# Re-placing TensorE's filler products in a fused attention and expert-lookup kernel: 470 products at 114 places for 356 at 47

## The chip, the cores and the metric

The kernel runs on one core of one Trainium2 chip. The metric is the device time of one launch in microseconds (us). Three runs of the kernel before were timed; their median is the time that the change is compared with.

## The reference

The reference patches 32 images of 3x64x64 (16x16 patches, a product with `w` and a bias), puts 77 text rows behind the 16 patch rows of each image, and passes the 93 positions through an attention block and a feed-forward block, each behind a layer norm and with a residual.

```
h = h + attn(layernorm(h))     # 8 heads of 64; q, k = elu(.)+1; state += v k^T; out = state q
h = h + ffn(layernorm(h))
```

The attention is linear and causal; its scan runs along the 32 images, with the positions as its batch, and its output goes through `Wo`, a residual and a layer norm of its own. The feed-forward block looks experts up by a product key: for each of 8 heads the query is normed, each half is scored against 64 keys, the 16 best of each half are kept, their 256 sums are cut to the 16 best, and a softmax over these weighs experts that are read at index `ix0 + ix1` from `expert_down` and `expert_up`:

```
inner = einsum('bsd,bshkd->bshk', hidden, down[fi]); out = einsum('bshk,bshko->bso', gelu(inner) * w, up[fi])
```

## The kernel before, in words

The rows are cut into 24 tiles of 128 (4 positions of 32 images), and each tile goes through some 40 small stages on five engines. There is no scheduler: the whole program is written as one list of stages for each engine, and semaphores, one for each kind of stage, order the engines against each other. Stages of many tiles are interleaved. The lists are written out singly for the first tiles and for the last; in between stands a loop `for i in range(12, 24)` (line 721 for TensorE), the same on each engine, whose pass `i` holds the attention of tile `i`, the key scores of tiles `i-2` and `i-3`, and the expert part of tiles `i-5` to `i-8`.

TensorE (the function under `@block.tensor`) does every product and every transposition. Those that matter here, by the line of their product: `hnT_ps` L340 (transposes the normed input of a tile), `qk_ps` L346 (queries and keys), `v_ps` L353, `at_ps` L359 and L363 (attention scores), `ot_ps` L372, `attn_ps` L379 and L381 (output product of the attention), `hn2T_ps` L387, `qc_ps` L392 and L394, `var_ps` L402, `vTa_ps` L409, `vTb_ps` L415, `scores_ps` L423 (key scores, tile `wide`), `norms_ps` L430 and L432, `inner_ps` L438 and L440, `kt1` L452, `kt2` L461 and L462, `kt3` L467, `hist1` and `hist2` L474 (32 small products for each half), `out_ps` L493 and L495. VectorE takes what comes from them: `ln2s` L1591 (layer-norm statistics of `attn_ps`), `topa` L1642 (first 8 of the best, from the scores that ScalarE copied at L993), `flo` L1625, and the long searches L1647 to L1662. `one_hot` ends with the product `wh` at L1765, once for each tile; its start is used below as the mark of a period. ScalarE empties PSUM (`yn` L951, `outc` L1071, `vsq` L981, `hn2T` L964, `hs` L1048); GpSimd forms `qks` L2161 and `gated` L2239.

A filler is a product that computes nothing that is used. It multiplies the bf16 identity with the mask into a PSUM bank that is free at that time, 128x512, and each `warm(n, bank, prior)` issues `n` of them:

```
def warm(n, bank, *prior):
    empty(pe, prior)
    for _ in range(n):
        mm(bank, ident_bf[:], mask_bf[:].rearrange("p c i -> p (c i)"), start=True, stop=True)
```

`empty(pe, prior)` waits until the stage that last read the bank is done, so a filler call can itself wait: `"gelu", i - 8` means that `gelu` of tile `i-8` has read the bank `fourth`. In its 356 fillers the kernel has 64 ahead of the loop, 7 in each of 12 passes of it (84), and 208 behind it. TensorE works its list in order, so a filler that is still running, or still waiting, holds up the stage behind it.

Of the kernel before, what the change touches and what calls it, by code (L numbers as in the profile page):

```python
# [69 lines left out]
def build(nc, xT, txt, identity, causal, centre, ind8, ind4, headmask, chunksel, tok_wT, tok_b, wqkT, wvT, woT, gamma,  # L70
          beta, ffn_wq, ffn_bq, ln_g, ln_b, keys, downT, up, groupsel, grouplow, out):
    with ExitStack() as ctx:
# [188 lines left out]
        def _(pe):  # L261
            mm = nc.tensor.matmul
# [65 lines left out]
            def conv1():  # L328
                conv_tile(1)
# [180 lines left out]
            at_ps(0, "pos", 0)  # L510
            warm(4, small[:].rearrange("p a b -> p (a b)"), "hnT", 0)
            ot_ps(0, "v", 0)
            pe.wait_ge(S["ld_wo"], 16)
            attn_ps(0, "hnT", 0)
# [9 lines left out]
            hn2T_ps(0, "hnT", 1)  # L524
            conv1()
            pe.wait_ge(S["bclT"], 1)
            pe.wait_ge(S["cselc"], 1)
# [15 lines left out]
            hnT_ps(2, "yn", 1)  # L543
            warm(4, fifth[:], "bclT", 0)
            qk_ps(2, "scores", 0)
# [24 lines left out]
            ot_ps(3, "sq", 2)  # L570
            vTa_ps(2, "vsq", 1)
            attn_ps(3, "sigma", 2)
            vTb_ps(2)
            scores_ps(2, "at", 3)
            hnT_ps(4, "yn", 3)
            warm(5, fifth[:], "bclT", 0)
            qk_ps(4, "scores", 2)
            hn2T_ps(3, "hnT", 4)
            v_ps(4, "ot", 3)
# [18 lines left out]
            kt1(1, "ktA3", 0)  # L598
            qk_ps(5, "scores", 3)
            kt2(1)  # L600
            inner_ps(1, "vsq", 3)
# [6 lines left out]
            at_ps(5, "pos", 5)  # L608
            warm(6, hist[:, 0, :], "hs2", 0)
            ot_ps(5, "v", 5)  # L610
            hist1(1, "hs2", 0)
            qc_ps(4, "ot", 5)
            hist2(1, "hs1", 1)
            var_ps(4, "ngm", 3)
            inner_ps(2, "gelu", 1)
            attn_ps(5, "sigma", 4)
            warm(6, fifth[:], "ktA3", 1)
            vTa_ps(4, "gelu", 2)
# [5 lines left out]
            kt1(2, "ktA3", 1)  # L624
            v_ps(6, "sq", 4)
            hn2T_ps(5, "ngm", 4)
            kt2(2)
# [15 lines left out]
            inner_ps(3, "vsq", 5)  # L643
            norms_ps(5, "outc", 1)
# [18 lines left out]
            hn2T_ps(7, "hnT", 8)  # L663
            warm(4, hist[:, 0, :], "hs2", 2)
            norms_ps(6, "hn2T", 7)
# [8 lines left out]
            kt3(4)  # L674
            attn_ps(8, "sigma", 7)
            hist1(3, "hs2", 2)
            scores_ps(7, "at", 8)
            hnT_ps(9, "yn", 8)
            hist2(3, "hs1", 3)
            qk_ps(9, "scores", 7)  # L680
            norms_ps(7, "hnT", 9)
            warm(11, mid[:], "ot", 8)
            hist1(4, "hs2", 3)
# [62 lines left out]
            inner_ps(17, "gelu", 16)  # L746
            warm(4, mid[:], "ot", 23)
            hn2T_ps(22, "yn", 23)
            qc_ps(22, "ot", 23)
            kt3(18)  # L750
            var_ps(22, "hn2T", 22)
            warm(8, wide[:, 0, :], "scores", 21)
            vTa_ps(22, "gelu", 17)
            out_ps(16, "sigma", 22)
            kt1(19, "ktA3", 18)
            vTb_ps(22)
            warm(15, wide[:, 0, :], "scores", 21)
            norms_ps(22, "outc", 16)
# [8 lines left out]
            warm(8, mid[:], "sq", 22)  # L767
            out_ps(17, "ngm", 22)
            kt3(19)
            hn2T_ps(23, "outc", 17)  # L770
            kt1(20, "ktA3", 19)
            warm(4, mid[:], "sq", 22)
            kt2(20)
            qc_ps(23, "sq", 22)
            vTa_ps(23, "gelu", 19)
            kt3(20)
            out_ps(18, "hn2T", 23)
            hist2(19, "hs2", 18)
# [7 lines left out]
            warm(4, fifth[:], "ktA3", 20)  # L786
            hist2(20, "hs1", 19)
# [5 lines left out]
            kt1(21, "ktA3", 20)  # L793
            warm(4, mid[:], "sq", 23)
            kt2(21)
            warm(24, mid[:], "sq", 23)
            kt3(21)
            warm(23, mid[:], "sq", 23)
            kt1(22, "ktA3", 21)
            warm(4, mid[:], "sq", 23)  # L800
            kt2(22)
            warm(10, mid[:], "sq", 23)
            kt3(22)
            warm(5, mid[:], "sq", 23)
            hist2(21, "hs1", 20)
            warm(4, mid[:], "sq", 23)
            hist1(21, "hs2", 21)
            out_ps(20, "outc", 19)
            kt1(23, "ktA3", 22)
            warm(4, mid[:], "sq", 23)  # L810
            kt2(23)
            kt3(23)
            warm(7, mid[:], "sq", 23)
            hist2(22, "hs1", 21)
            inner_ps(22, "gelu", 21)
            hist1(22, "hs2", 22)
            out_ps(21, "outc", 20)
            warm(9, mid[:], "sq", 23)
            inner_ps(23, "gelu", 22)
            warm(6, mid[:], "sq", 23)  # L820
            hist2(23, "hs1", 22)
            warm(4, mid[:], "sq", 23)
            hist1(23, "hs2", 23)
            out_ps(22, "outc", 21)
            warm(13, mid[:], "sq", 23)
            out_ps(23, "outc", 22)
# [1651 lines left out]
```

## Time and profile before

| | us |
|---|---|
| runs of the kernel before, median (lowest, highest) | 726.37 (724.09, 727.25) |
| the profiled execution, its own time | 727.27 |
| its span, first to last instruction | 725.5 |
| TensorE busy | 617.6 (85%) |
| VectorE busy | 643.2 (89%) |
| ScalarE busy | 543.1 (75%) |
| GpSimd busy | 352.4 (49%) |
| mean granted TensorE clock | 0.960 |

The clock is given as a share of 2.4 GHz; 0.5 is the lower of the two levels, 1.2 GHz. The profile calls TensorE's products PE and its weight loads PEld, VectorE DVE, ScalarE ACT and GpSimd POOL. In rows of stages the columns are start, length, engine, line, operation, tiles, shapes, count, and in brackets how long the engine sat idle ahead of them and what ended that. A matmul in fp32 shows as two records, and some records of 512-column products are missing, so that a run of 7 fillers can show as 6; the count of weight loads is complete.

### The profile page before, as it was taken

The numbers are of one execution on the slowest core, as the hardware profiler recorded it, in microseconds if no ns is written. First come the engines' busy times: TensorE is split into PE (matmuls) and PEld (weight loads), VectorE is DVE, ScalarE is ACT, GpSimd is POOL, SyncE is SP. The second block draws the span as 40 slices with busy tenths as digits, with TensorE's granted clock in tenths as the row PEclk, the third lists the DMA queues.
The fourth block names the chain that finished last, engine by engine and source line by source line (L and its number), as shares of the span: only waits on it lengthen the run. The fifth ranks groups of instructions, "written<-read, shape, count | busy, mean of one in ns | idle before, by whom it ended". The sixth has DMA issues, their size and how long they took to land.

```text
span 725.5 us, 19710 instructions
## 1 busy us (share of the span) xinstructions
PE 617.6 (85%) x5499; PEld 475.0 (65%) x5554; DVE 643.2 (89%) x5488; ACT 543.1 (75%) x1021; POOL 352.4 (49%) x566
## 2 busy tenths in 40 slices
PE   4798888798888888888988888988889887988987
PEld 3476766566675766777767777767677675555454
DVE  1617999999999997999999999899999999999962
ACT  4577787797778768978988977888978988546542
POOL 2113266355444746456456554545554565434744
PEclk9899999999999989999999999899999999999999
DMA  7300000000000000000000000000000000000000
GB/s 174 138 1 1 1 2 2 5 1 5 7 2 1 2 2 5 6 1 6 5 2 7 5 2 5 5 2 7 5 2 6 5 5 2 5 8 2 3 6 12
DMA packets 9928, 8.43 MB, mean 12 GB/s; under 512 B 2389, under 2 KB 8762, under 8 KB 9690
## 3 DMA queue, kind: packets, MB, share of 16 engines
q1 hardware_dynamic: 9818, 7.16, 3.8%
q8 instruction: 45, 0.74, 0.4%
q14 instruction: 65, 0.53, 0.2%
HBM read 5.63 MB, written 1.52 MB: 10 GB/s over the span
## 4 chain that ended last, share of the span: by engine, by line
DVE 57%; ACT 16%; PE 16%; issue 6%; POOL 1%; ACTq 0%; DVEq 0%; POOLq 0%
DVE ohlo L1763 10%; DVE rest L1647 8%; DVE idx L1657 7%; DVE idx L1662 6%; DVE top L1642 5%; DVE top L1652 5%; DVE wh L1765 4%; PE wide L423 3%; PE wide L346 2%; DVE crest L1726 2%; DVE clast L1740 2%; DVE ctop L1733 2%; PE mid L394 1%; DVE ctop L1720 1%; DVE ohhi L1759 1%
## 5 line engine op out<-in xcount | busy, mean ns | idle before, releaser
L1763 DVE TENSOR_SCALAR ohlo<-kt 128x256 bf16<-128x256 bf16 x768 | 106.3, 231 | 0.0
L2194 POOL TENSOR_TENSOR cell<-sv 128x32 f32<-128x32 f32 (+3 forms) x240 | 75.0, 353 | 63.7 <-issue 51.0
L2161 POOL TENSOR_TENSOR qks<-negs,poss 128x1024 f32<-128x1024 f32 x24 | 57.0, 2375 | 53.1 <-ACT negs L930 24.7
L1657 DVE FIND_INDEX8 idx<-top,scs 128x8 uint32<-128x64 f32 x384 | 75.6, 218 | 0.1
L1662 DVE FIND_INDEX8 idx<-top,rest 128x8 uint32<-128x64 f32 x384 | 75.7, 219 | 0.0
L1647 DVE MATCH_REPLACE8 rest<-top,scs 128x64 f32<-128x64 f32 x384 | 75.1, 206 | 0.0
L346 PE MATMUL wide<-hnTs,wqk 128*128 128x128 f32 x384 | 56.3, 309 | 1.8 <-ACT hnTs L916 1.3
L346 PEld LDWEIGHTS wide<-hnTs,wqk 128*128 128x128 f32 x384 | 53.7, 224 | 4.0 <-ACT hnTs L916 2.5
L1048 ACT ACTIVATE hs<-hist 128x384 f32<-128x384 f32 x96 | 41.6, 489 | 17.1 <-PE hist L474 17.1
L1642 DVE MAX8 top<-scs 128x8 f32<-128x64 f32 x384 | 52.1, 208 | 2.3 <-ACT scs L993 1.7
L423 PE MATMUL wide<-kbd,vTs 128*128 128x256 f32 x192 | 52.3, 420 | 0.9 <-ACT vTs L977 0.8
L2228 POOL TENSOR_TENSOR gs<-hs 128x512 f32<-128x512 f32 x24 | 31.0, 1290 | 45.0 <-ACT hs L1048 27.2
L474 PEld LDWEIGHTS hist<-wh,ohlo 128*128 128x128 bf16 x1536 | 43.4, 96 | 14.1 <-DVE wh L1765 7.2
L1652 DVE MAX8 top<-rest 128x8 f32<-128x64 f32 x384 | 52.4, 208 | 0.1
L2171 POOL TENSOR_TENSOR hb<-ygs,hb 128x128 f32<-128x128 f32 x24 | 11.0, 456 | 85.3 <-DVE wh L1765 77.6
L474 PE MATMUL hist<-wh,ohlo 128*128 128x48 bf16 x1536 | 46.5, 183 | 6.7 <-DVE wh L1765 4.2
L423 PEld LDWEIGHTS wide<-kbd,vTs 128*128 128x128 f32 x192 | 38.2, 209 | 9.2 <-issue 3.0
L921 ACT ACTIVATE negs<-wide 128x1024 f32<-128x1024 f32 x24 | 24.5, 1020 | 24.5 <-PE wide L346 24.5
L1765 DVE TENSOR_TENSOR wh<-kt,ohhi 128x3072 bf16<-128x3072 bf16 x24 | 42.0, 1748 | 0.0
L268 PE MATMUL mid<-mask_bf,ident_bf 128*128 128x512 bf16 x168 | 40.2, 379 | 0.7
L2166 POOL TENSOR_TENSOR ygs<-yns,gam 128x128 f32<-128x128 f32 x24 | 11.0, 457 | 53.9 <-ACT yns L951 53.8
L1740 DVE MATCH_REPLACE8 clast<-ctop,crest 128x52 f32<-128x52 f32 x192 | 35.2, 196 | 0.0
(197 smaller groups left out, 1839.4 us busy)
## 6 DMA issues: line engine op xcount, KB each, us to landing
hs<-in_xT_dram SPq DMA_DIRECT2D x1, 1536.0 KB
out_dram<-out_sb SPq DMA_DIRECT2D x93, 16.0 KB, 1.5
h_all<-in_txt_dram SPq DMA_DIRECT2D x4, 240.0 KB, 5.0
wqk<-in_wqkT_dram SPq DMA_DIRECT2D x1, 512.0 KB, 3.8
wtok<-in_tok_wT_dram SPq DMA_DIRECT2D x1, 384.0 KB
h_all<-in_txt_dram SPq DMA_DIRECT2D x4, 64.0 KB, 2.2
wv<-in_wvT_dram SPq DMA_DIRECT2D x1, 256.0 KB, 4.0
fwq<-in_ffn_wq_dram SPq DMA_DIRECT2D x1, 256.0 KB
```

The source lines that it names most:

```text
L346: last = mm(wide[:, c // CH, (c % CH) * P:(c % CH + 1) * P], wqk[:, c * P:(c + 1) * P], hnTs[:], start=True, stop=True)
L423: last = mm(wide[:, c // 2, (c % 2) * 256:(c % 2 + 1) * 256], vTs[:, c, :], kbd[:].rearrange("p a b -> p (a b)"), start=True, stop=True)
L474: last = mm(hist[:, g // 8, (g % 8) * 48:(g % 8) * 48 + 48], ohlo[:, c * NGRP + group].rearrange("p l q -> p (l q)"), wh[:].rearrange("p s ...
L1642: last = V.max(top[:, n, 0:8], scs[:, t % 2, n, :])
L1647: last = V.match_replace(rest[:, n, :], top[:, n, 0:8], scs[:, t % 2, n, :], LOW)
L1652: last = V.max(top[:, n, 8:16], rest[:, n, :])
L1657: last = V.max_index(idx[:, n, 0:8], top[:, n, 0:8], scs[:, t % 2, n, :])
L1662: last = V.max_index(idx[:, n, 8:16], top[:, n, 8:16], rest[:, n, :])
L1763: V.tensor_scalar(ohlo[:, :, i, :], lo, i - MIDDLE, None, ALU.is_equal)
L1765: last = V.tensor_tensor(wh[:], k[:, 2:2 + SPLIT].rearrange("p s (o t) -> p s o t", o=1).broadcast_to([P, SPLIT, HI, 2 * P]), ohhi[:].rear ...
L2161: G.tensor_tensor(qks[:].rearrange("p c i -> p (c i)"), negs[:], poss[:], ALU.add).then_inc(S["qk"], 1)
L2194: last = G.tensor_tensor(c[:, :, first:first + rows * cols].rearrange("p m (a b) -> p m a b", a=rows), lists[:, :, 0, a:a + rows].rearrang ...
```

## The change

Only the TensorE list is changed, and in it only calls of `warm`. Where there were 47 places with fillers there are 114, with 470 products in place of 356. 137 of them stand ahead of the loop (64 before), 12 in each pass of the loop (7 before; 144 in all), and 189 behind it (208 before). The other engines' lists stay as they are. The loop:

```diff
                 hist2(i - 7, "hs1", i - 7)
-                warm(7, fourth[:], "gelu", i - 8)
+                warm(9, fourth[:], "gelu", i - 8)
                 hn2T_ps(i - 2, "yn", i - 1)
+                warm(1, fourth[:], "gelu", i - 8)
                 hnT_ps(i, "hn2T", i - 2)
...
                 kt1(i - 5, "ktA3", i - 6)
+                warm(1, wide[:, 0, :], "pos", i)
                 inner_ps(i - 7, "vsq", i - 2)
                 kt2(i - 5)
                 at_ps(i, "pos", i)
                 hist1(i - 6, "hs2", i - 7)
+                warm(1, fourth[:], "gelu", i - 7)
                 norms_ps(i - 2, "outc", i - 8)
                 ot_ps(i, "v", i)
```

Ahead of the loop, two of some forty lines, around tile 2 and around the first pass:

```diff
             v_ps(2, "ot", 1)
+            warm(4, fifth[:], "bclT", 0)
             hn2T_ps(1, "ngm", 0)
...
             vTb_ps(1)
+            warm(5, fifth[:], "bclT", 0)
             attn_ps(2, "sigma", 1)
...
             hist1(5, "hs2", 4)
+            warm(3, fifth[:], "ktA3", 5)
             hnT_ps(11, "yn", 10)
```

Behind the loop some calls grow, some shrink and some go:

```diff
             hist1(18, "hs2", 17)
-            warm(14, mid[:], "sq", 22)
             hist2(18, "hs1", 18)
...
             hist2(19, "hs2", 18)
-            warm(4, wide[:, 0, :], "scores", 22)
             hist1(19, "hs2", 19)
             var_ps(23, "outc", 18)
+            warm(8, wide[:, 0, :], "scores", 22)
             vTb_ps(23)
-            warm(6, fifth[:], "ktA3", 20)
+            warm(8, fifth[:], "ktA3", 20)
             scores_ps(23, "scores", 22)
...
             out_ps(22, "outc", 21)
-            warm(13, mid[:], "sq", 23)
             out_ps(23, "outc", 22)
```

TensorE's list inside one pass of the loop, from the end of the attention of the tile before to the queries of the next, as it was (L268 is a filler):

```order
L379 MATMUL small<-hns,ident 128x128
L381 MATMUL small<-wo,ots 128x128 x4
L467 MATMUL fifth<-kt,minus_bf 128x256
L474 MATMUL hist<-wh,ohlo 128x48 x32
L268 MATMUL fourth<-mask_bf,ident_bf 128x512 x7
L387 MATMUL small<-ident,hn2s 128x128
L340 MATMUL small<-ident,hns 128x128
L392 MATMUL mid<-csel_bf,bclT 128x512
```

and the same place in the changed kernel:

```order
L379 MATMUL small<-hns,ident 128x128
L381 MATMUL small<-wo,ots 128x128 x4
L467 MATMUL fifth<-kt,minus_bf 128x256
L474 MATMUL hist<-wh,ohlo 128x48 x32
L268 MATMUL fourth<-mask_bf,ident_bf 128x512 x9
L387 MATMUL small<-ident,hn2s 128x128
L268 MATMUL fourth<-mask_bf,ident_bf 128x512
L340 MATMUL small<-ident,hns 128x128
L392 MATMUL mid<-csel_bf,bclT 128x512
```

Nothing but the fillers has moved: two more ahead of the transposition L387, one between the two transpositions.

The last products of TensorE's list, as they were:

```order
L474 MATMUL hist<-wh,ohlo 128x48 x32
L268 MATMUL mid<-mask_bf,ident_bf 128x512 x4
L474 MATMUL hist<-wh,ohlo 128x48 x32
L493 MATMUL small<-hb,ident 128x128
L495 MATMUL small<-ups,gated 128x128 x4
L268 MATMUL mid<-mask_bf,ident_bf 128x512 x13
L493 MATMUL small<-hb,ident 128x128
L495 MATMUL small<-ups,gated 128x128 x4
```

and as they are in the changed kernel:

```order
L474 MATMUL hist<-wh,ohlo 128x48 x64
L268 MATMUL mid<-mask_bf,ident_bf 128x512 x3
L493 MATMUL small<-hb,ident 128x128
L495 MATMUL small<-ups,gated 128x128 x4
L493 MATMUL small<-hb,ident 128x128
L495 MATMUL small<-ups,gated 128x128 x4
```

The four fillers between the two halves of `hist` are gone, three stand behind them, and the 13 ahead of the last `out_ps` are gone.

## Rows read from the trace of the kernel before

**Rows 1.** The chain that ended last, shares of the span by engine and line.
```profile
DVE 57%; ACT 16%; PE 16%; issue 6%; POOL 1%; ACTq 0%; DVEq 0%; POOLq 0%
```
**Rows 2.** Stretches: start:end, length, busy and count by engine, clock, DMA, GB/s.
```profile
295.65:589.28 293.63, 258.91 (x2400) 209.47 (x2421) 285.32 (x2487) 248.90 (x463) 159.05 (x253) 0.95 0.02 4
...
259.25:295.65 36.40, 31.92 (x256) 25.71 (x257) 32.08 (x280) 28.00 (x49) 19.90 (x38) 0.86 0.01 3
...
589.28:624.50 35.22, 29.87 (x264) 22.09 (x267) 35.21 (x320) 28.99 (x57) 16.65 (x26) 1.00 0.02 6
```
**Rows 3.** Stretches again: five of the eleven periods from one L1765 to the next.
```profile
295.65:321.57 25.92, 22.23 (x212) 18.20 (x212) 25.90 (x228) 20.98 (x42) 14.43 (x23) 0.93 0.02 4
...
348.21:375.77 27.56, 25.14 (x226) 20.20 (x228) 25.92 (x227) 24.14 (x44) 14.49 (x23) 0.94 0.02 4
375.77:401.69 25.92, 22.47 (x222) 17.93 (x223) 25.90 (x228) 22.82 (x43) 14.45 (x23) 1.00 0.02 5
401.69:427.62 25.93, 22.34 (x212) 18.10 (x213) 25.91 (x227) 21.09 (x42) 14.43 (x23) 0.93 0.02 4
...
454.22:483.72 29.50, 27.06 (x229) 21.74 (x230) 25.98 (x227) 24.50 (x44) 14.49 (x23) 0.88 0.02 4
```
**Rows 4.** PE in order of time, in the period from 454.22.
```profile
464.80 1.98 PE L372 MATMUL mid<-atm,vs 128*64 128x128 f32 x16
466.70 3.78 PE L423 MATMUL wide<-kbd,vTs 128*128 128x256 f32 x8
470.28 0.64 PE L379 MATMUL small<-hns,ident 128*128 128x128 f32 x2
470.70 1.19 PE L381 MATMUL small<-wo,ots 128*128 128x128 f32 x8
```
**Rows 5.** PE in order of time, in the period from 375.77.
```profile
378.29 0.37 PE L438 MATMUL fourth<-glow_bf,gsel_bf 4*128 4x512 bf16 x1 [0.54 <-ACT vsqs L981]
...
383.54 0.35 PE L430 MATMUL small<-ident,vars_ 8*128 8x8 f32 x2 [0.52 <-ACT out_sb L1071]
...
384.81 1.09 PE L372 MATMUL mid<-atm,vs 128*64 128x128 f32 x16
385.84 1.99 PE L423 MATMUL wide<-kbd,vTs 128*128 128x256 f32 x8
...
392.79 0.30 PE L387 MATMUL small<-ident,hn2s 128*128 128x128 f32 x1 [1.19 <-ACT yns L951]
393.54 0.30 PE L340 MATMUL small<-ident,hns 128*128 128x128 f32 x1 [0.46 <-ACT hn2T_r L964]
```
**Rows 6.** DVE in order of time, in the period from 454.22.
```profile
471.93 0.30 DVE L1591 BATCH_NORM_STATS2 stats<-small 128x6 f32<-128x128 f32 x1 [2.79 <-PE small L381]
```
**Rows 7.** Fillers in PE's order of time: at 2.4 GHz, and at 1.2 GHz (655 us).
```profile
618.58 3.18 PE L268 MATMUL wide<-mask_bf,ident_bf 128*128 128x512 bf16 x14 [0.16 <-issue]
...
656.39 2.34 PE L268 MATMUL fifth<-mask_bf,ident_bf 128*128 128x512 bf16 x5 [0.34 <-issue]
```
**Rows 8.** PE in order of time, around 68 us (tile 2).
```profile
68.30 0.79 PE L379 MATMUL small<-hns,ident 128*128 128x128 f32 x2 [1.49 <-ACT ots L942]
68.89 1.91 PE L381 MATMUL small<-wo,ots 128*128 128x128 f32 x8
```
**Rows 9.** Who waited for whom on DVE, 624 to 725 us: total, times, longest.
```profile
DVE top L1642 <- ACT scs L993: 1.0, 1, 1.0
```
**Rows 10.** PE in order of time, behind the loop and at the end.
```profile
630.91 0.96 PE L474 MATMUL hist<-wh,ohlo 128*128 128x48 bf16 x32 [0.45 <-ACT hs L1048]
...
717.60 2.97 PE L268 MATMUL mid<-mask_bf,ident_bf 128*128 128x512 bf16 x12
720.50 0.49 PE L493 MATMUL small<-hb,ident 128*128 128x128 f32 x2
720.83 1.06 PE L495 MATMUL small<-ups,gated 128*128 128x128 f32 x8
```

More of the change, by code:

```diff
@@ L510, in _ @@
             at_ps(0, "pos", 0)
-            warm(4, small[:].rearrange("p a b -> p (a b)"), "hnT", 0)
+            warm(7, small[:].rearrange("p a b -> p (a b)"), "hnT", 0)
             ot_ps(0, "v", 0)
+            warm(2, wide[:, 0, :], "at", 0)
             pe.wait_ge(S["ld_wo"], 16)
@@ L525, in _ @@
             conv1()
+            warm(1, wide[:, 0, :], "pos", 1)
             pe.wait_ge(S["bclT"], 1)
@@ L543, in _ @@
             hnT_ps(2, "yn", 1)
-            warm(4, fifth[:], "bclT", 0)
+            warm(2, fifth[:], "bclT", 0)
             qk_ps(2, "scores", 0)
@@ L571, in _ @@
             vTa_ps(2, "vsq", 1)
+            warm(2, fifth[:], "bclT", 0)
             attn_ps(3, "sigma", 2)
             vTb_ps(2)
+            warm(2, fifth[:], "bclT", 0)
             scores_ps(2, "at", 3)
+            warm(1, fifth[:], "bclT", 0)
             hnT_ps(4, "yn", 3)
-            warm(5, fifth[:], "bclT", 0)
+            warm(3, fifth[:], "bclT", 0)
             qk_ps(4, "scores", 2)
+            warm(2, fifth[:], "bclT", 0)
             hn2T_ps(3, "hnT", 4)
@@ L585, in _ @@
             kt2(0)
+            warm(2, fourth[:], "vsq", 2)
             kt3(0)
@@ L592, in _ @@
             attn_ps(4, "sigma", 3)
+            warm(4, fifth[:], "ktA3", 0)
             pe.wait_ge(S["wgc"], 1)
@@ L599, in _ @@
             qk_ps(5, "scores", 3)
+            warm(5, mid[:], "ot", 4)
             kt2(1)
@@ L608, in _ @@
             at_ps(5, "pos", 5)
-            warm(6, hist[:, 0, :], "hs2", 0)
+            warm(10, hist[:, 0, :], "hs2", 0)
             ot_ps(5, "v", 5)
@@ L613, in _ @@
             hist2(1, "hs1", 1)
+            warm(4, fifth[:], "ktA3", 1)
             var_ps(4, "ngm", 3)
             inner_ps(2, "gelu", 1)
+            warm(2, fifth[:], "ktA3", 1)
             attn_ps(5, "sigma", 4)
-            warm(6, fifth[:], "ktA3", 1)
+            warm(4, fifth[:], "ktA3", 1)
             vTa_ps(4, "gelu", 2)
@@ L625, in _ @@
             v_ps(6, "sq", 4)
+            warm(2, hist[:, 0, :], "hs2", 1)
             hn2T_ps(5, "ngm", 4)
@@ L635, in _ @@
             attn_ps(6, "sigma", 5)
+            warm(4, fifth[:], "ktA3", 2)
             hist1(2, "hs2", 1)
             scores_ps(5, "at", 6)
+            warm(3, fifth[:], "ktA3", 2)
             hnT_ps(7, "yn", 6)
@@ L643, in _ @@
             inner_ps(3, "vsq", 5)
+            warm(3, fifth[:], "ktA3", 2)
             norms_ps(5, "outc", 1)
@@ L649, in _ @@
             hn2T_ps(6, "outc", 2)
+            warm(1, fifth[:], "ktA3", 2)
             qc_ps(6, "ot", 7)
@@ L653, in _ @@
             kt1(3, "ktA3", 2)
+            warm(2, hist[:, 0, :], "hs2", 2)
             vTb_ps(6)
@@ L663, in _ @@
             hn2T_ps(7, "hnT", 8)
-            warm(4, hist[:, 0, :], "hs2", 2)
+            warm(6, hist[:, 0, :], "hs2", 2)
             norms_ps(6, "hn2T", 7)
@@ L675, in _ @@
             attn_ps(8, "sigma", 7)
+            warm(1, wide[:, 0, :], "at", 8)
             hist1(3, "hs2", 2)
             scores_ps(7, "at", 8)
+            warm(2, mid[:], "ot", 8)
             hnT_ps(9, "yn", 8)
             hist2(3, "hs1", 3)
+            warm(1, mid[:], "ot", 8)
             qk_ps(9, "scores", 7)
             norms_ps(7, "hnT", 9)
-            warm(11, mid[:], "ot", 8)
+            warm(14, mid[:], "ot", 8)
             hist1(4, "hs2", 3)
@@ L688, in _ @@
             ot_ps(9, "v", 9)
+            warm(2, fifth[:], "ktA3", 4)
             attn_ps(9, "hn2T", 8)
@@ L691, in _ @@
             vTa_ps(8, "vsq", 7)
+            warm(3, fifth[:], "ktA3", 4)
             var_ps(8, "yn", 9)
+            warm(2, fifth[:], "ktA3", 4)
             hnT_ps(10, "sigma", 8)
@@ L705, in _ @@
             var_ps(9, "ngm", 8)
+            warm(2, hist[:, 0, :], "hs2", 4)
             ot_ps(10, "sq", 9)
@@ L746, in _ @@
             inner_ps(17, "gelu", 16)
-            warm(4, mid[:], "ot", 23)
+            warm(10, mid[:], "ot", 23)
             hn2T_ps(22, "yn", 23)
@@ L750, in _ @@
             kt3(18)
+            warm(1, wide[:, 0, :], "scores", 21)
             var_ps(22, "hn2T", 22)
-            warm(8, wide[:, 0, :], "scores", 21)
+            warm(7, wide[:, 0, :], "scores", 21)
             vTa_ps(22, "gelu", 17)
+            warm(2, wide[:, 0, :], "scores", 21)
             out_ps(16, "sigma", 22)
@@ L756, in _ @@
             vTb_ps(22)
-            warm(15, wide[:, 0, :], "scores", 21)
+            warm(14, wide[:, 0, :], "scores", 21)
             norms_ps(22, "outc", 16)
@@ L766, in _ @@
             inner_ps(19, "gelu", 18)
-            warm(8, mid[:], "sq", 22)
+            warm(7, mid[:], "sq", 22)
             out_ps(17, "ngm", 22)
@@ L770, in _ @@
             hn2T_ps(23, "outc", 17)
+            warm(2, mid[:], "sq", 22)
             kt1(20, "ktA3", 19)
-            warm(4, mid[:], "sq", 22)
+            warm(3, mid[:], "sq", 22)
             kt2(20)
             qc_ps(23, "sq", 22)
+            warm(1, wide[:, 0, :], "scores", 22)
             vTa_ps(23, "gelu", 19)
@@ L777, in _ @@
             out_ps(18, "hn2T", 23)
+            warm(1, wide[:, 0, :], "scores", 22)
             hist2(19, "hs2", 18)
-            warm(4, wide[:, 0, :], "scores", 22)
             hist1(19, "hs2", 19)
             var_ps(23, "outc", 18)
+            warm(8, wide[:, 0, :], "scores", 22)
             vTb_ps(23)
-            warm(6, fifth[:], "ktA3", 20)
+            warm(8, fifth[:], "ktA3", 20)
             scores_ps(23, "scores", 22)
             inner_ps(20, "vT", 23)
-            warm(4, fifth[:], "ktA3", 20)
+            warm(3, fifth[:], "ktA3", 20)
             hist2(20, "hs1", 19)
@@ L793, in _ @@
             kt1(21, "ktA3", 20)
-            warm(4, mid[:], "sq", 23)
+            warm(3, mid[:], "sq", 23)
             kt2(21)
-            warm(24, mid[:], "sq", 23)
+            warm(23, mid[:], "sq", 23)
             kt3(21)
@@ L799, in _ @@
             kt1(22, "ktA3", 21)
-            warm(4, mid[:], "sq", 23)
+            warm(3, mid[:], "sq", 23)
             kt2(22)
@@ L803, in _ @@
             kt3(22)
-            warm(5, mid[:], "sq", 23)
+            warm(4, mid[:], "sq", 23)
             hist2(21, "hs1", 20)
-            warm(4, mid[:], "sq", 23)
             hist1(21, "hs2", 21)
@@ L809, in _ @@
             kt1(23, "ktA3", 22)
-            warm(4, mid[:], "sq", 23)
+            warm(3, mid[:], "sq", 23)
             kt2(23)
+            warm(2, mid[:], "sq", 23)
             kt3(23)
-            warm(7, mid[:], "sq", 23)
+            warm(8, mid[:], "sq", 23)
             hist2(22, "hs1", 21)
@@ L816, in _ @@
             hist1(22, "hs2", 22)
+            warm(2, mid[:], "sq", 23)
             out_ps(21, "outc", 20)
@@ L819, in _ @@
             inner_ps(23, "gelu", 22)
-            warm(6, mid[:], "sq", 23)
+            warm(5, mid[:], "sq", 23)
             hist2(23, "hs1", 22)
-            warm(4, mid[:], "sq", 23)
             hist1(23, "hs2", 23)
+            warm(3, mid[:], "sq", 23)
             out_ps(22, "outc", 21)
-            warm(13, mid[:], "sq", 23)
             out_ps(23, "outc", 22)
```

## The prediction

> **What bounds the kernel now.** First the chain of work that ended last: 57% of it is VectorE and 16% TensorE [rows 1], so TensorE's pace counts only where VectorE waits for it. Then the span cut into stretches. I cut the loop at the start of L1765, which comes once for each tile. The reader should subtract VectorE's busy time from the length. Over the eleven periods from 295.65 to 589.28 us that is 293.63 - 285.32 = 8.3 us of idle VectorE [rows 2]. The periods differ: 25.92 us with VectorE full, but 27.56 and 29.50 us in others, with the same 25.9 to 26.0 us of VectorE's work in each [rows 3]. What is long is not the work but the wait. So 25.92 us is the floor of a period, and VectorE sets it; 11 x 25.92 = 285.1 us, and the loop stands 8.5 us above that.
>
> The clock column goes along with it: 1.00 in a period of 25.92 us, 0.94 in that of 27.56, 0.88 in that of 29.50 [rows 3]. But 0.93 also stands beside 25.92 and 25.93 us: a stretch at the lower level costs the span only where it meets the wrong stages. In order of time one sees which. In the period of 29.50 us `ot_ps` (L372) takes 1.98 us and `scores_ps` (L423) 3.78 us, and `attn_ps` ends at 471.89 us [rows 4]; in the period at full clock they take 1.09 and 1.99 us [rows 5]. 1.2 GHz adds 2.7 us to these two alone, and the statistics of VectorE that read `attn_ps` come after 2.79 us of idle [rows 6]. That one wait is a third of the loop's 8.3 us. So there is something to win by keeping the clock up, some 1% of the span, and no more in the loop than these 8.3 us.
>
> **The change, term by term.** The profiled execution took 727.27 us, 0.9 us above the median of the runs and beside the highest of them; the sum is made against it. One filler lasts 0.216 us start to start at 2.4 GHz ((3.18 - 0.38) / 13 in the row of 14, a last one alone taking 0.38) and 0.43 us at 1.2 GHz ((2.34 - 0.63) / 4, the last alone 0.63) [rows 7].
>
> *(a) The loop, cost of the fillers.* Five more in each pass are 1.08 us, 13 us over twelve passes. Each stands ahead of a stage for which TensorE sat idle even at full clock: 1.19 us ahead of `hn2T_ps` for two more fillers (0.43), 0.46 ahead of `hnT_ps` for one (0.22), 0.54 ahead of `inner_ps` for one, 0.52 ahead of `norms_ps` for one [rows 5]. All fit; between a filler and what follows lies up to 0.16 us more [rows 7], so the tightest, ahead of `hnT_ps`, keeps some 0.1 us. TensorE is busy 22.47 of 25.92 us in such a period [rows 3], so it does not become the bound by its sum either. I cost them at 0; the cover is TensorE waiting for ScalarE's copies, and what goes if it is gone is priced under the rivals.
>
> *(b) The loop, gain.* At most the 8.3 us of idle VectorE. Whether every stretch at 1.2 GHz goes, the trace can't say: two periods with the same seven fillers and nearly the same work of TensorE, 22.47 and 22.34 us, ran at 1.00 and 0.93 [rows 3]. More activity just where it was thin should remove most. I leave one stretch like that of the 27.56 us period, 27.56 - 25.92 = 1.6 us, and take -6.7. Bounds 0 and -8.3.
>
> *(c) The stretch ahead of it, 259.25 to 295.65 us.* The clock is 0.86 and VectorE idles 36.40 - 32.08 = 4.3 us [rows 2]. The change adds three fillers ahead of `hnT_ps` of tile 11 and none from there to the loop, where most of the low stretch lies. Bounds 0 and -4.3; I take -1.0, near the small end.
>
> *(d) Around 68 us.* `attn_ps` of tile 2 runs at 1.2 GHz, after 1.49 us of idle, from 68.30 to 70.80 us [rows 8]: 2.50 us for ten records. As half of that at 2.4 GHz it would be 1.2 us less. Five fillers now stand in that idle. VectorE waits for it. Bounds 0 and -1.2; I take -0.8.
>
> *(e) Tile 23's key scores.* VectorE waits 1.0 us for the copy of the scores [rows 9], behind fillers at 1.2 GHz, spaced 0.43 us [rows 7]. The eight fillers now ahead of `vTb_ps` stand in an idle stretch and should keep the clock, but two more stand between `vTb_ps` and `scores_ps`, and 0.4 us of that may be on the path. Bounds -1.0 and +0.9 (the two at 1.2 GHz); I take -0.6.
>
> *(f) The end.* The 13 fillers before the last `out_ps` cover 717.6 to 720.5 us, and nothing hides `out_ps` [rows 10]. With them gone TensorE idles about 2.7 us, and the last ten records may run at 1.2 GHz, as in (d) 1.2 us longer. Bounds 0 and +1.2; I take +1.0. The 14 fillers between the halves of `hist` of tile 18 go too; TensorE will sit idle there some 3.5 us (their length and the 0.45 us behind them [rows 10]) and may be slow after it. VectorE is full there (35.21 of 35.22 us up to 624.50 [rows 2]), so that costs 0; bounds 0 and +1.6, the price of the stretch in (b).
>
> *(g) Everything else.* Outside the loop there are 54 more fillers net (73 more ahead, 19 fewer behind), 11.7 us of TensorE. If they were placed by idle time, they are covered; where one overruns, it holds up an fp32 stage by a part of 0.216 us. I take five such overruns of 0.2 us on the path, +1.0; bounds 0 and +3 (a quarter of them).
>
> Sum: 727.27 - 6.7 - 1.0 - 0.8 - 0.6 + 1.0 + 1.0 = 720.2 us, 0.9% under the median of 726.37. (a) is 0 in it. About 0.5%, 3.6 us, is what a measurement of this kernel can tell from no change; the three runs shown lie 3.2 us apart.
>
> **The rivals.**
>
> *R1, the clock falls as before.* For it: how the same seven fillers gave 1.00 and 0.93 in neighbouring periods [rows 3]; it isn't the amount over a period that decides, and idle pieces of 0.1 to 0.8 us stay at many places. Against it: a whole period ran at 1.00 with pieces of 0.46, 0.52, 0.54 and 1.19 us in it [rows 5]. Then (b) to (e) shrink to a quarter, 0.25 x 9.1 = 2.3 us, and (f) and (g) cost 2.0: 727.27 - 2.3 + 2.0 = 727 us, no change. A rule bears on this: the Trainium skill, "TensorE: Matmul & The Clock Gate", section "A second HAM failure mode: psum-queue depth-cycling", says that short idle pieces between groups of products, where PSUM banks are cycled, can be frequent enough for the clock to swing. By that rule the time would be R1's 727; the period at 1.00 speaks against it here.
>
> *R2, everything low goes.* (b) 8.3, (c) 3, (d) and (e) 2.2, nothing given back: 727.27 - 13.5 = 713.8 us. Against it: (c) has few of the new fillers, and the end has lost its own.
>
> *R3, the fillers land on the path (slower).* The chain `hnT_ps`, `qk_ps`, exponential, `qks`, `at_ps` goes through ScalarE and GpSimd and back to TensorE within a pass, and its margin ahead of `hnT_ps` is only about 0.1 us by (a). If the new filler there and those ahead of `hn2T_ps` overrun, half of the 1.08 us falls on VectorE's period: 12 x 0.54 = 6.5 us. With the gain of R1 that is 727 + 6.5 = 733.5 us. The point from which it decides: filler and gap ahead of `hnT_ps` longer than 0.46 us, which a filler at 1.2 GHz with its 0.43 us nearly is. Against it: at full clock VectorE is busy 25.90 of 25.92 us [rows 3], with pieces of idle TensorE on the same chain, so a delay of 0.1 us there need not reach it.
>
> *R4, the change does less than it says.* A filler call waits for its bank, so it may run late instead of in the gap, as the one for `gelu` of tile `i-7` ahead of `norms_ps`. It would then take from the stage behind it. That is R3 in small, and is in its chance.
>
> **How the numbers follow.** The forecast (around 720) 0.50, R1 0.27, R2 0.11, R3 with R4 0.12. Of the forecast's 0.50 nearly all lies under 722.7 us, which is 0.5% under the median, and so does R2: faster 0.60. R1 spreads about 727, from 723 to 730, and is nearly all "same"; with a little of the others 0.28. Slower 0.12. The range leaves out R3 and the lowest part of R2: from 714.5 to 727.0 us; its upper end takes in half of R1.
>
> **What would show it.** Right: a mean granted clock of 0.98 or more; periods of the loop within 0.1 us of 25.9 with at most one or two longer; the wait of L1591 for L381 gone from the loop; TensorE's idle ahead of L387 down from 1.2 to about 0.7 us, and ahead of L340 to about 0.2; the last `out_ps` longer than 1.4 us. Wrong: the clock still 0.96 (R1); a period above 26 us at a clock of 1.00, with VectorE waiting for TensorE behind fillers (R3); or periods near 25.9 us but a time not lower, which would mean that what bounds the ends outside the loop took it back.

## The result, and the profile after

The changed kernel takes 715.85 us (median of 4 runs, 715.76 to 718.2), against 726.33 us before (one run more than the three shown above): ratio 0.9867, 95% interval 0.9846 to 0.9887. By the medians it is 10.5 us or 1.4% faster, by the ratio 1.3%; 720.2 us was forecast in a range from 714.5 to 727.0. One of the 21 runs of the kernel before that e9 to e12 were timed beside took 1451.62 us, in the slow state, and counts in no ratio. The profiled execution took 715.92 us, 11.35 us less than that of before, and its span is 714.1 us. The mean granted clock is 0.988, where it was 0.960.

TensorE's total went up and the time down, as the busy times of the page show:

```profile
PE 631.5 (88%) x5668; PEld 464.1 (65%) x5668; DVE 643.0 (90%) x5488; ACT 544.8 (76%) x1021; POOL 359.5 (50%) x566
```

PE is busy 13.9 us more with 114 more products; VectorE has the same 643 us in a shorter span. The stretches, cut at the same stages as before (the columns are those of [rows 2]), tell where the time went:

```profile
293.08:578.68 285.60, 260.74 (x2479) 198.64 (x2478) 284.90 (x2489) 250.17 (x463) 159.15 (x253) 1.00 0.02 5
257.46:293.08 35.62, 32.00 (x262) 24.81 (x261) 32.19 (x280) 27.77 (x49) 19.95 (x38) 0.90 0.01 3
293.08:319.02 25.94, 23.82 (x229) 18.18 (x228) 25.91 (x228) 22.84 (x43) 14.46 (x23) 1.00 0.02 5
344.94:370.85 25.91, 23.68 (x228) 18.04 (x227) 25.89 (x229) 22.70 (x43) 14.46 (x23) 1.00 0.02 5
...
448.67:474.79 26.12, 23.76 (x228) 18.12 (x227) 25.90 (x228) 22.90 (x43) 14.47 (x23) 1.00 0.02 5
```

The eleven periods of the loop took 293.63 us [rows 2] and take 285.60: 8.03 us. The clock is 1.00 over all of them, each lies between 25.91 and 26.12 us, and VectorE idles 285.60 - 284.90 = 0.7 us. Part of the 8.03 us is the luck of the profiled execution of the kernel before: the same seven fillers took 292.08 to 292.14 us for these periods in three later profiles (e2, e10, e11 below), against which 285.60 is 6.5 us less. The stretch ahead of it gave 0.8 us (36.40 [rows 2] to 35.62). Everything up to the first `wh` gave 1.8 us (its start moved from 111.94 to 110.18 us), and the end from 589.28 us another 0.8. These are the 11.4 us by which the span is shorter.

Inside a pass, TensorE in order of time, the places of [rows 5] with their new fillers (L268):

```profile
372.57 0.38 PE L268 MATMUL wide<-mask_bf,ident_bf 128*128 128x512 bf16 x1
373.29 0.37 PE L438 MATMUL fourth<-glow_bf,gsel_bf 4*128 4x512 bf16 x1 [0.34 <-ACT vsqs L1015]
...
378.01 0.38 PE L268 MATMUL fourth<-mask_bf,ident_bf 128*128 128x512 bf16 x1
378.70 0.35 PE L430 MATMUL small<-ident,vars_ 8*128 8x8 f32 x2 [0.31 <-ACT out_sb L1105]
...
379.97 1.09 PE L372 MATMUL mid<-atm,vs 128*64 128x128 f32 x16
380.99 1.99 PE L423 MATMUL wide<-kbd,vTs 128*128 128x256 f32 x8
...
385.08 2.10 PE L268 MATMUL fourth<-mask_bf,ident_bf 128*128 128x512 bf16 x9
387.94 0.30 PE L387 MATMUL small<-ident,hn2s 128*128 128x128 f32 x1 [0.76 <-ACT yns L985]
388.07 0.38 PE L268 MATMUL fourth<-mask_bf,ident_bf 128*128 128x512 bf16 x1
388.70 0.30 PE L340 MATMUL small<-ident,hns 128*128 128x128 f32 x1 [0.24 <-ACT hn2T_r L998]
```

In this pass each filler took its place out of the idle time and no more: 1.19 us became 0.76, 0.46 became 0.24, 0.54 became 0.34, 0.52 became 0.31. What was late for VectorE is gone. These were VectorE's waits over the eleven periods before (total, times, longest):

```profile
DVE stats L1591 <- PE small L381: 5.5, 3, 2.8
DVE floor_n L1625 <- PE small L432: 1.5, 5, 0.5
DVE rs L1599 <- ACT sd L946: 0.8, 2, 0.4
DVE top L1642 <- issue: 0.2, 1, 0.2
```

Now only the following are left; `ln2s`, which is L1625 in the changed kernel, and `flo` have no row at all:

```profile
DVE top L1676 <- issue: 0.2, 1, 0.2
DVE rs L1633 <- ACT sd L980: 0.2, 1, 0.2
```

### The profile page after: what moved, and what is told of

It is laid out like the page before. It is cut to its first block, busy times and chain, and to the rows that moved or that the text cites. A ratio compares the mean times of both kernels' runs of the same rounds, so it can differ in the third digit from the quotient of the medians.

```text
span 714.1 us, 19993 instructions
## 1 busy us (share of the span) xinstructions
PE 631.5 (88%) x5668; PEld 464.1 (65%) x5668; DVE 643.0 (90%) x5488; ACT 544.8 (76%) x1021; POOL 359.5 (50%) x566
## 4 chain that ended last, share of the span: by engine, by line
DVE 73%; PE 8%; ACT 7%; issue 5%; POOL 2%; POOLq 0%; ACTq 0%; DVEq 0%
DVE ohlo L1797 13%; DVE rest L1681 10%; DVE idx L1691 9%; DVE idx L1696 8%; DVE top L1686 6%; DVE top L1676 6%; DVE wh L1799 5%; DVE crest L1760 3%; DVE clast L1774 3%; DVE ctop L1767 3%; DVE ctop L1754 2%; DVE ohhi L1793 2%; ACT scs L1027 1%; PE wide L423 1%; PE hist L474 1%
## 5 line engine op out<-in xcount | busy, mean ns | idle before, releaser
L346 PE MATMUL wide<-hnTs,wqk 128*128 128x128 f32 x384 | 49.5, 284 | 2.3 <-ACT hnTs L950 1.9
L346 PEld LDWEIGHTS wide<-hnTs,wqk 128*128 128x128 f32 x384 | 46.4, 198 | 4.7 <-ACT hnTs L950 3.3
L423 PE MATMUL wide<-kbd,vTs 128*128 128x256 f32 x192 | 49.1, 400 | 0.3 <-ACT vTs L1011 0.2
L1681 DVE MATCH_VALUE_LOAD rest<-top,scs 128x8 f32 x384 | 44.6, 116 | 0.1
L1799 DVE TENSOR_TENSOR wh<-kt,ohhi 128x3072 bf16<-128x3072 bf16 x24 | 43.5, 1813 | 0.0
L1691 DVE MATCH_VALUE_LOAD idx<-top,scs 128x8 f32 x384 | 41.1, 109 | 0.0
L268 PE MATMUL mid<-mask_bf,ident_bf 128*128 128x512 bf16 x165 | 41.0, 391 | 0.0
L423 PEld LDWEIGHTS wide<-kbd,vTs 128*128 128x128 f32 x192 | 35.6, 196 | 7.9 <-issue 2.4
L1696 DVE MATCH_VALUE_LOAD idx<-top,rest 128x8 f32 x384 | 39.0, 105 | 0.0
```

The lines of the kernel that those rows point to most:

```text
L346: last = mm(wide[:, c // CH, (c % CH) * P:(c % CH + 1) * P], wqk[:, c * P:(c + 1) * P], hnTs[:], start=True, stop=True)
L423: last = mm(wide[:, c // 2, (c % 2) * 256:(c % 2 + 1) * 256], vTs[:, c, :], kbd[:].rearrange("p a b -> p (a b)"), start=True, stop=True)
L1681: last = V.match_replace(rest[:, n, :], top[:, n, 0:8], scs[:, t % 2, n, :], LOW)
L1691: last = V.max_index(idx[:, n, 0:8], top[:, n, 0:8], scs[:, t % 2, n, :])
L1696: last = V.max_index(idx[:, n, 8:16], top[:, n, 8:16], rest[:, n, :])
L1799: last = V.tensor_tensor(wh[:], k[:, 2:2 + SPLIT].rearrange("p s (o t) -> p s o t", o=1).broadcast_to([P, SPLIT, HI, 2 * P]), ohhi[:].rear ...
```

## Experiments

All times are medians. Each kernel was timed beside the kernel before, in three groups that each ran on a chip of its own: its median was 726.76 us beside e1 to e4, 726.00 beside e5 to e8 and 727.21 beside e9 to e12. Across groups the ratios are what can be compared. Stretches and waits come from one profiled execution of each kernel.

**e1, the loop's fillers alone.** The kernel before with this edit only:

```diff
-                warm(7, fourth[:], "gelu", i - 8)
+                warm(9, fourth[:], "gelu", i - 8)
                 hn2T_ps(i - 2, "yn", i - 1)
+                warm(1, fourth[:], "gelu", i - 8)
...
+                warm(1, wide[:, 0, :], "pos", i)
                 inner_ps(i - 7, "vsq", i - 2)
...
+                warm(1, fourth[:], "gelu", i - 7)
                 norms_ps(i - 2, "outc", i - 8)
```

> The kernel before with the change's five extra fillers in each loop pass and nothing else. Clock theory: the eleven periods of the loop all come to about 25.93 us, which gives back 8.3 us of VectorE's idle time; the rest (some 3 us) stays: about 718 us. Rival, the parts outside the loop carry the gain: 722 us or more, with loop periods above 26.5 us left.

Measured: 720.82 us, ratio 0.9907 (0.9877 to 0.9937). The stretch of the eleven periods:

```profile
297.26:582.85 285.59, 255.42 (x2446) 198.71 (x2478) 284.88 (x2488) 250.19 (x463) 159.16 (x253) 1.00 0.02 5
```

The loop is as flat as in the whole change, 285.59 us, from this edit alone. The time is 2.8 us above the 718 expected: ahead of the loop this execution ran at 1.2 GHz in other places than that of before, among them one for which VectorE waited 2.3 us near 250 us. Its loop began at 297.26 us, 1.6 us later than that of before. So the mechanism stands, and the sum missed two things: the stages ahead of the loop, left as they were, don't fall slow at the same places in each execution, and the loop's gain of 8 us was counted against one profile, with a loop of 293.63 us, where 6.5 us is what three other profiles of the seven fillers give.

**e2, everything but the loop.** The changed kernel with the loop's one `warm(7, ...)` of before.

> The changed kernel with the loop's fillers as before (7 in a pass, one place). Clock theory: loop periods of 26.5 to 29.5 us come back at a clock of 0.93 or so in them, and the time is 3 us under the kernel before: about 723 us. Rival, what stands ahead of the loop shifts the loop against the clock's own rhythm and that alone frees it: 718 us or less, with all periods at 25.9 us.

Measured: 723.18 us, ratio 0.9950 (0.9925 to 0.9975), as the clock theory said. The stretch, and what VectorE waited for in it:

```profile
291.35:583.43 292.08, 257.52 (x2402) 207.49 (x2423) 284.94 (x2489) 249.64 (x463) 159.00 (x253) 0.95 0.02 4
```
```profile
DVE stats L1622 <- PE small L381: 5.1, 4, 2.8
DVE floor_n L1656 <- PE small L432: 1.0, 3, 0.4
```

The long periods are back, the longest wait being again 2.8 us for `attn_ps`, as in [rows 6], although the loop began at 291.35 us and not at 295.65. The rival, that such a shift of the loop in time would free it, falls. e1 gave 5.9 us and e2 3.6 us on the same runs of before; together 9.5 us, and the change 10.5.

**e3, the same count at one place.** The changed kernel, the loop's twelve fillers of a pass together:

```diff
-                warm(9, fourth[:], "gelu", i - 8)
+                warm(12, fourth[:], "gelu", i - 8)
                 hn2T_ps(i - 2, "yn", i - 1)
-                warm(1, fourth[:], "gelu", i - 8)
...
-                warm(1, wide[:, 0, :], "pos", i)
...
-                warm(1, fourth[:], "gelu", i - 7)
```

> The changed kernel, but the loop's 12 fillers of a pass all in one place, ahead of hn2T_ps. If the number of fillers is what counts: 716 us, as the change. If the place counts: the idle pieces ahead of norms_ps and inner_ps stay bare, attn_ps and scores_ps go on meeting 1.2 GHz in some passes, periods of 27 us and more stay: 719 to 723 us. If the 12 overrun the wait for yn (5 more are 1.08 us, idle was 1.19 us), all periods grow by some tenths.

Measured: 720.44 us, ratio 0.9904 (0.9875 to 0.9933). TensorE in order of time in one of the passes that were slow, from the place left bare on:

```profile
357.17 0.35 PE L430 MATMUL small<-ident,vars_ 8*128 8x8 f32 x2 [0.80 <-ACT out_sb L1102]
357.45 1.05 PE L432 MATMUL small<-i,vsqs 128*128 128x4 f32 x8
358.44 1.12 PE L372 MATMUL mid<-atm,vs 128*64 128x128 f32 x16
359.49 3.60 PE L423 MATMUL wide<-kbd,vTs 128*128 128x256 f32 x8
```

and the loop's stretch with VectorE's waits in it:

```profile
296.73:584.54 287.81, 262.25 (x2460) 207.03 (x2481) 284.58 (x2489) 251.03 (x464) 159.15 (x253) 0.98 0.02 5
```
```profile
DVE stats L1622 <- PE small L381: 2.6, 4, 0.8
```

With all 144 fillers the loop still has four stretches at 1.2 GHz. The one shown sets in some 2 us behind the bare idle piece of 0.80 us ahead of `norms_ps`, and `scores_ps` takes 3.60 us in place of 1.99; in the other three `scores_ps` is slow too (2.98 to 3.68 us). The loop is 2.2 us longer than with the same fillers spread, and in this profile these 2.2 us are what the place is worth. The number gave the larger part: 5.8 us against the profile of before, 4.3 us against the other three profiles with seven fillers. e3 was profiled once, so the 2.2 us rest on one execution, but no profile of a kernel with the fillers spread (eight of them) has such a stretch in its loop. The rest of the difference to the change lies ahead of the loop and at the last stage, where the two kernels are the same: see e5 and e6.

**e4, past the idle time.** The changed kernel with four fillers in place of one between the two transpositions.

```diff
                 hn2T_ps(i - 2, "yn", i - 1)
-                warm(1, fourth[:], "gelu", i - 8)
+                warm(4, fourth[:], "gelu", i - 8)
                 hnT_ps(i, "hn2T", i - 2)
```

> The changed kernel with four fillers in place of one between hn2T_ps and hnT_ps of the loop (3 x 0.216 = 0.65 us more in each pass, past the 0.46 us of idle there). Slower theory R3 (VectorE waits for this chain): each of twelve periods grows by 0.4 to 0.6 us, +5 to +7 us on the changed kernel: 721 to 723 us. Rival, the chain has slack beyond TensorE's own idle pieces: periods stay at 25.93 us and the time at 716 us.

Measured: 718.5 us (715.72 to 719.1), ratio 0.9866 (0.9831 to 0.9901). TensorE in order of time, and the loop's stretch:

```profile
391.31 0.30 PE L387 MATMUL small<-ident,hn2s 128*128 128x128 f32 x1 [0.75 <-ACT yns L985]
391.45 1.03 PE L268 MATMUL fourth<-mask_bf,ident_bf 128*128 128x512 bf16 x4
392.31 0.27 PE L340 MATMUL small<-ident,hns 128*128 128x128 f32 x1
```
```profile
296.45:582.00 285.55, 260.33 (x2478) 201.84 (x2511) 284.88 (x2488) 250.07 (x463) 159.07 (x253) 1.00 0.02 5
```

`hnT_ps` comes 1.00 us behind `hn2T_ps` (391.31 to 392.31) where it was 0.76 (387.94 to 388.70): all idle time is used and 0.24 us more. The loop is not a tenth longer. The slower theory R3 falls at this size: TensorE may be 0.24 us late there in each pass and VectorE does not see it. A larger overrun was not tried. What it takes above the change lies again ahead of the loop, which began at 296.45 us and not at 293.08.

**e5, the change again, and e6 to e8 beside it.**

> The changed kernel itself, run beside the three that follow so that they can be held against it on one chip. 716 to 718.5 us: its runs so far differ by whether stretches at 1.2 GHz fall near 148 and 188 us, which cost about 1.6 us each where they do.

Measured: 716.27 us (6 runs, 714.9 to 719.12), ratio 0.9877 (0.9840 to 0.9914). The loop took 285.63 us in this execution too. Outside the loop executions of one program differ: in e3 and e4, whose program ahead of the loop is the change's own, VectorE waited 2.3 us near 150 us and 2.7 us near 195 us behind stretches at 1.2 GHz, and in the profiles of the change and of e5 0.6 and 1.1 us. Such differences are of the size of the 4.2 us over which e5's runs spread; its slower runs were not profiled, so that they are the cause is argued and not shown.

**e6, the removed fillers put back behind the loop.**

```diff
             hist1(18, "hs2", 17)
+            warm(14, mid[:], "sq", 22)
             hist2(18, "hs1", 18)
...
             out_ps(22, "outc", 21)
+            warm(13, mid[:], "sq", 23)
             out_ps(23, "outc", 22)
```

> The changed kernel with two runs of fillers put back behind the loop: 14 between hist1 and hist2 of tile 18, and 13 ahead of the last out_ps. If the removed fillers cost nothing and only guard the clock: within 0.5 us of the changed kernel in most runs, up to 1.1 us faster in runs whose last out_ps would have met 1.2 GHz (it then lasts 1.4 us in all of them in place of up to 2.5 us). If they held the path up, as the chain of waits of the kernel before could be read (it names fillers for 2.8 us of its last 5): 0.5 to 2 us slower than the changed kernel.

Measured: 717.43 us (714.59 to 719.11), ratio 0.9887 (0.9849 to 0.9925), no difference from e5 that these runs can tell. The last stage of the program, which single profiles show as it ended, says more than the times. TensorE at the end of e3, of e5 and of e6:

```profile
714.83 0.79 PE L493 MATMUL small<-hb,ident 128*128 128x128 f32 x2 [2.74 <-POOL gated L2270]
715.42 1.91 PE L495 MATMUL small<-ups,gated 128*128 128x128 f32 x8
```
```profile
708.03 0.67 PE L493 MATMUL small<-hb,ident 128*128 128x128 f32 x2 [2.74 <-POOL gated L2273]
708.49 1.92 PE L495 MATMUL small<-ups,gated 128*128 128x128 f32 x8
```
```profile
706.77 2.97 PE L268 MATMUL mid<-mask_bf,ident_bf 128*128 128x512 bf16 x13
709.69 0.49 PE L493 MATMUL small<-hb,ident 128*128 128x128 f32 x2
710.01 1.06 PE L495 MATMUL small<-ups,gated 128*128 128x128 f32 x8
```

Without the 13 fillers TensorE idles 2.74 us and the last `out_ps`, which nothing hides, took 2.50, 2.38 or, in the profile of the change, 1.38 us; with them 1.38 us. So term (f) is real, up to 1.1 us, and is paid in some executions: in six of the nine profiles without the 13 fillers, and in none of the five with them. The fillers do not hold the stage up either. From the start of the last `wh` to the end of the span it is 14.94 to 15.01 us with them, and 14.93 to 15.01 us in the three profiles without them in which the clock stayed up.

**e7 and e8, fillers where the change left idle time.** e7:

```diff
             kt1(6, "ktA3", 5)
+            warm(1, wide[:, 0, :], "pos", 11)
             inner_ps(4, "vT", 9)
             kt2(6)
             at_ps(11, "pos", 11)
+            warm(2, fourth[:], "gelu", 4)
             norms_ps(9, "outc", 3)
```

and e8, besides:

```diff
             out_ps(2, "ngm", 5)
+            warm(6, fifth[:], "ktA3", 2)
             ot_ps(7, "v", 7)
...
-            warm(4, fifth[:], "ktA3", 1)
+            warm(5, fifth[:], "ktA3", 1)
             vTa_ps(4, "gelu", 2)
             vTb_ps(4)
+            warm(1, fifth[:], "ktA3", 1)
             hnT_ps(6, "yn", 5)
```

> The changed kernel with one filler ahead of inner_ps of tile 4 and two ahead of norms_ps of tile 9, just ahead of the loop, where TensorE idles 1.8 us and then runs 6.8 us at 1.2 GHz in the changed kernel (VectorE idles 2.9 us behind it). Clock theory: that stretch goes or shrinks, 1.5 to 2.9 us faster than the changed kernel: about 713.5 us. Rival, three fillers are too few there or the fall comes anyway a little later: same time, with the stretch still at 1.2 GHz.

> As e7, and also six fillers ahead of ot_ps of tile 7 (1.6 us idle near 185 us) and two single ones near 145 us. Clock theory: the stretches near 148 and 188 us go too, so its runs lie closer together, at or under 713.5 us, up to 3 us below the changed kernel's slower runs. Rival, more fillers there only push work: 0.5 us or more slower than e7.

Measured: e7 715.30 us (714.35 to 716.97), ratio 0.9857 (0.9823 to 0.9891); e8 715.44 us (714.51 to 716.38), ratio 0.9862 (0.9828 to 0.9897). Neither is clear of e5's 716.27 us. The stretch at 1.2 GHz ahead of the loop was half as long in the profile of e7 as in that of the change, but so it was in e5 without the edit; in that of e8 it was gone, and e12 (below), which has the same fillers there, had it in full. So three fillers there don't settle it: inconclusive. e8's six runs lie within 1.9 us of each other where e5's lie within 4.2; that fits the edits near 148 and 188 us, and six runs don't prove it.

**e9, no fillers in the loop.** The changed kernel without the twelve.

> The changed kernel with no filler at all in the loop (12 fewer in each of 12 passes). Clock theory: TensorE drops to 1.2 GHz in most passes and the periods grow to 27.5 to 30 us: 730 to 745 us. Rival, the fillers matter little and only the change's places do: 724 us, as e2.

Measured: 732.41 us, ratio 1.0078 (1.0051 to 1.0105): slower than the kernel before. The stretch, and VectorE's waits in it:

```profile
292.28:595.25 302.97, 258.20 (x2343) 218.74 (x2354) 285.51 (x2487) 250.13 (x464) 159.12 (x253) 0.90 0.02 4
```
```profile
DVE stats L1621 <- PE small L381: 12.5, 7, 2.8
DVE floor_n L1655 <- PE small L432: 3.5, 9, 0.7
```

No filler, 7 at one place, and 12 spread give 302.97, 292.08 (e2) and 285.60 us for the same eleven periods, clock 0.90, 0.95 and 1.00. VectorE's work is 285 us in all three. This is the clock's price in this loop: 17.4 us from none to twelve.

**e10 and e11, ahead of the loop only, behind it only.** The kernel before with the change's calls up to the loop, and with those behind it.

> The kernel before with the change's fillers ahead of the loop only (137 in place of 64). If they carry what e2 gained: about 723 us, with the end of the period that holds 68 us earlier by 1.5 us. If not: 726 us.

> The kernel before with the change's calls behind the loop only (189 fillers in place of 208). By the terms (e) and (f): up to 1 us less at tile 23's key scores, up to 1.1 us more at the last out_ps: 725.5 to 727 us, no difference that can be told.

Measured: e10 724.21 us, ratio 0.9965 (0.9936 to 0.9993); e11 726.09 us, ratio 0.9995 (0.9973 to 1.0016). Behind the loop nothing is won or lost that the times can tell (in the profiles, from the end of the eleven periods to the end of the span, it is 136.2 us before, 135.4 us in e11 and in the change, and 136.4 and 136.3 us in e3 and e5, whose last `out_ps` was slow); ahead of it a little is won. The first `wh` came 1.0 us earlier in e10, not 1.5: 110.97 us after 111.94. The three parts add up: the ratios of e1, e10 and e11 multiplied give 0.9867, which is the change's own.

**e12, the best of the parts.** e8's edits and e6's together.

> e8's kernel with the 14 and the 13 fillers of e6 put back behind the loop, which guard the last out_ps. If the parts add: 0 to 1.1 us under e8, about 714.5 us, and 1 to 2 us under the changed kernel. If filler gains are used up: 715.4 us, as e8.

Measured: 714.28 us (5 runs, 713.12 to 715.63), ratio 0.9833 (0.9810 to 0.9855), against 0.9877 (0.9840 to 0.9914) of the change in e5. Its median is the lowest of all and its lowest two runs are below every other, though the chip is not that of e5; the intervals of the ratios overlap, so that it beats the change is likely and not shown.

## Why the prediction was right, and where its terms were off

The direction and the mechanism were as put: VectorE sets the pace, it lost time where `attn_ps` or `scores_ps` ran at 1.2 GHz, and five more fillers in a pass keep the clock up. 10.5 us were measured where 6.1 us were forecast for the median. That is inside the range, but nearer to R2's 713.8 us than to the forecast. Of the signs that it named all came but one: the last `out_ps` took 1.38 us in the profile, not more than 1.4. Two periods were above 26 us at a clock of 1.00 (26.12 and 26.08), which would have spoken for R3 had VectorE waited for TensorE in them; its only waits were the two of 0.2 us above, neither of them for TensorE. The terms, against the two profiled executions:

- (a), the cost of the loop's fillers, 0: right. All four idle pieces shrank by about the fillers' own time, and e4 shows that 0.24 us more in each pass cost nothing either. The margin was put too small: the 0.16 us of [rows 7] is idle time ahead of a filler, not behind it, and ahead of `hnT_ps` 0.24 us were left, not 0.1.
- (b), the loop, -6.7: it gave -8.0. The one slow stretch that was left over in the sum did not come, in any profile of a kernel with the spread fillers (the change, e1, e4 to e8, e12). But the loop of before in the other three profiles with its seven fillers was 1.5 us shorter than in the one that the sum was made on; against those the gain is 6.5 us. The forecast of -6.7 is close to that by luck: it left 1.6 us for a stretch that did not stay, and it counted from a loop that was 1.5 us slower than usual. That the place counts, which the sum had only as a hope, is worth 2.2 us in e3's profile.
- (c), ahead of the loop, -1.0: -0.8 in the profiled execution. e5's gave -2.4 us with the same program. The kernels with the lines of before there took 36.40, 36.35 (e11) and 35.14 us (e1), so single profiles don't settle this term.
- (d), around 68 us, -0.8: `attn_ps` of tile 2 lost its slow stretch, 2.50 us down to 1.39, which is 1.1 us, near the bound. From `hn2T_ps` of tile 1, at 58 us, to the first `wh` it is 51.8 to 51.9 us in all eleven profiles with the new lines ahead of the loop, and 53.0 to 53.1 us in the three with the old. In e1 and e11, which have the old lines, `attn_ps` itself was not slow, but products from 59 us on were, and the time was lost all the same. Both show 1.20 us of idle TensorE ahead of `hn2T_ps` of tile 1, where the change has four new fillers and 0.34 us; so these fillers probably took part, and not only the five ahead of `attn_ps`. The first `wh` came 1.8 us earlier; the other 0.6 us of it stood already at 58 us (`hn2T_ps` of tile 1 at 58.31 us after 58.92). They are no gain of the fillers that can be told, since with the new lines this start lies anywhere from 58.28 to 59.87 us.

```profile
66.14 1.25 PE L268 MATMUL fifth<-mask_bf,ident_bf 128*128 128x512 bf16 x5
67.69 0.49 PE L379 MATMUL small<-hns,ident 128*128 128x128 f32 x2 [0.30 <-ACT ots L976]
68.02 1.06 PE L381 MATMUL small<-wo,ots 128*128 128x128 f32 x8
```

- (e), tile 23's scores, -0.6: the end from 589.28 us gave -0.8 in all, 0.6 of it in this stretch (31.42 us down to 30.86), where VectorE's wait of 1.0 us [rows 9] is 0.2 us now.
- (f), the last `out_ps`, +1.0: 0 in the profiled execution, whose clock fell only as the stage ended, and up to 1.1 in others (e6). The mean of the nine profiles without the 13 fillers is 0.6. TensorE did sit idle between the halves of `hist` of tile 18, for 3.46 us, and did run mostly at 1.2 GHz behind it (granted clock 0.61 from 621.18 to 625.60), and VectorE was full there, 22.13 of 22.13 us in that period: 0, as said:

```profile
620.38 0.96 PE L474 MATMUL hist<-wh,ohlo 128*128 128x48 bf16 x32 [3.46 <-ACT hs L1082]
621.18 4.44 PE L268 MATMUL mid<-mask_bf,ident_bf 128*128 128x512 bf16 x12
```

- (g), overruns elsewhere, +1.0: nothing of it was found. Between the first `wh` and 257.46 us, where TensorE shows 59 more products than before, the time is the same to 0.03 us and VectorE's idle time to 0.06 us.

Forecast gain and profiled execution lie 4.3 us apart (7.1 and 11.35 us). Nearly all of it is (f) and (g), 2.0 us of cost that did not come, (b) and (d), 1.3 and 0.3 us of gain priced under their bounds, and the 0.6 us at 58 us, for which the sum had no term. The last, the 8.0 us of (b) in place of 6.5, and (f) at 0 are luck of single executions. R1, that the clock would fall all the same, fell: idle pieces of 0.24 to 0.76 us remain in every pass and the clock stays at 1.00 over 285 us. The Trainium skill, "TensorE: Matmul & The Clock Gate", section "A second HAM failure mode: psum-queue depth-cycling", says that short idle pieces between groups of products can come often enough for the clock to swing. The loops with seven fillers and with none agree (mean clocks of 0.95 and 0.90); that of the change does not, since it kept short pieces and its clock did not swing. R3 was tried up to 0.24 us a pass and had no price.

## What to carry to other kernels

Find the engine that sets the pace, cut the span at one of its stages that comes once a tile, and compare the lengths with its busy time: the difference is all that a better TensorE clock can give. Put fillers into each idle piece of TensorE, a little less than the piece is long, rather than many into one; what they cost is read from the idle time that is left ahead of the next stage. Profile the kernel before more than once: here one profile of its loop was 1.5 us longer than three others. Count a filler's removal ahead of a stage that nothing hides as a risk, even where TensorE has nothing to do.

## What the runs showed of the hardware

- Executions of the same program differ in where TensorE drops to 1.2 GHz outside the well-filled stretches: e5's six runs lie 4.2 us apart, and the profiles of e3 and e4 have slow stretches near 150 and 195 us, ahead of the loop, that the profile of e5 has not, under the same instructions.
- A slow stretch costs far less than its length. In the loop of before the mean clock was 0.95, so about a tenth of its 293.6 us, some 29 us (an estimate from these two numbers), ran at 1.2 GHz. It cost 8.0 us; stretches that VectorE's work covered cost nothing, as in the period of 25.92 us at 0.93 [rows 3].
- TensorE's weight loads were busy for less time with 114 more of them, 464.1 us after 475.0. Loads last longer at 1.2 GHz: in the trace of before the eight loads of `scores_ps` keep the load unit busy for 2.53 us at a granted clock of 0.50 (466.70 to 470.40 us) and for 1.43 us at 1.00 (385.84 to 387.80). With none, seven and twelve fillers in a pass the loop's loads were busy for 218.7 (e9), 207.5 (e2) and 198.6 us.
